# Gate in PSUM, row-tiled scores, last-stage weights loaded last, casts behind the gated row's copy, dummies dealt anew

## The chip, the cores and the metric

The kernel runs on the 8 cores of one Trainium2 chip, each core on its own 32 of the 256 tokens of each of 4 batch entries. The metric is the device time of the slowest core in microseconds, the median of several runs.

## The reference, cut to what matters

Two layers, each an attention and a feed-forward block, each with a residual and a layer norm in front (`_layernorm`). Cut to the formulas:

```
# layer 0 attention (2 heads of 128): scores summed over the batch, masked, floored; W * Y is the gated row
Q, K, V = x Wh, ctx Wh, ctx Wh
A = max(|sum_b (Q K^T / sqrt(128)) * Dn|, 1);  O = A V;  Y = groupnorm(O)
x = x + (relu(x wg) * Y) wo
# layer 0 FFN: 2 shared units and 16 experts of 176, top 6 of softmax(x gate_w^T)
x = x + shared(x) + sum_e c_e * (silu(x w13g_e) * (x w13u_e)) w2_e
# layer 1 attention: the 32 rows of a core are the channels of one head, length 256
x = x + gamma * softmax(q k^T / sqrt(32)) v         # per batch entry b
# layer 1 FFN (704 wide): activations and weights rounded to 8-bit steps by row
q(v) = clip(round(v / s), -127, 127) * s,  s = max(max|v| / 127, 1e-8)
y = (silu(q(x) q(w_gate)^T) * (q(x) q(w_up)^T));  x = x + q(y) q(w_down)^T
```

## The kernel before, in words

One launch, written for the five engines with semaphores by hand; each engine runs its own list in order, so the order of the lines is the schedule. The 128 partitions of a core are its 4 x 32 tokens (batch entry b in rows 32b to 32b+31), the free dimension is 256.

*Start* (up to L913): attention of layer 0. Its last part is the gated row `wy`, turned on TensorE (`turn_tokens(WYT_PS, ...)`, L903), copied out by ScalarE (half 0, L762) and VectorE (half 1, L531), multiplied with `wo` (L908), normed (L490 to L496), turned again, and split into `xt_hi` (L765) and `xt_lo` (L539).

*Experts* (L919 to L988): 18 units of 176, `up(e)` (L929: six products), the gate and up halves in one of 5 PSUM banks, `silu` on ScalarE (L774), `hidden` on VectorE (L564), `turn_hidden` (L944), `hidden_copy` (L574), `down(e)` (L954), all into `ACC`. `up` runs up to 5 units ahead. The up weights come as f32 (`up_raw`, 12 buffers), are cast on ScalarE to fp32r (`high_weights`, L707) and their rest is formed on GpSimd (`low_weights`, L436), both in `WBUFS` = 6 buffers; a product needs both (`w_lo`). The router (`gate_top`, `gate_weights`, L542 to L557) works on VectorE with one exponential on ScalarE (L767).

*Transfers*: all issued by SyncE in one queue (L359 to L405): small inputs, `up_weights(k)`, whose issue waits for a free `up_raw` buffer from k = 12 on, five pieces of `down_w` (`down_weights(i)`, five chunks of 128 hidden rows each; unit 11, the twelfth, is the first to read chunk 15, in piece 3), `w1n`, `w2n`, the keys in four parts and the values.

*Weights of the last FFN*: `weight_rows` takes row maxima on VectorE (L584) at steps `ROWS_AT` of the experts, `weight_scales` makes scales and inverses (L589, L590), ScalarE multiplies and rounds (`scale_weights`, L734), TensorE turns them (`turn_weights`, L961), ScalarE copies them out as bf16 (L713). The scales themselves are turned at unit 17 (L940), copied (L572), written to DRAM (L403) and read back broadcast to all partitions as `sw_b` (L405), which L664 and L693 read.

*Tail* (L991 on): five early weight turns, `warm(WARM_LN3, 1)`, scores (L1001: 8 products with all 128 partitions as contraction, the keys of b standing in a `[128, 4, 256]` tile that is zero elsewhere), `maximum` (L613), `exponential` (L791), `inverse_sums` (L619), probabilities of b = 0 to 2 scaled on GpSimd (L468), of b = 3 on VectorE (L637), turned (L1008, L1030), copied out (L623, L796, L804, L641), `values3` (L1017), late weight turns, ten dummies, quantization (L647 to L656), turn (L1046), copy (L811), gate and up products (L1054), L664, silu (L817), L474 and L669, quantization of the hidden row (L672 to L686), turn (L1064), down product (L1072), output.

`warm(n, b)` (L826 to L829) issues n products of zeros into a bank that nobody reads: dummies that keep TensorE at work. They stand in its list in front of the wait they are meant to fill, so they delay what stands behind them if they end after that wait.

GpSimd's `inverse_deviation` (L423) makes 1/sqrt(var + eps) of a norm by two instructions (L428, L429).

Of the kernel before, what the change touches and what calls it, by code (L numbers as in the profile page):

```python
# [40 lines left out]
WBUFS = 6  # L41
# [8 lines left out]
WARM_LN3 = 4  # L50
WARM_QUANT = 10
WARM_HIDDEN = 16
WARM_TURN = 2
SCALES_TURN = 17
# [4 lines left out]
SCALE3 = 1.0 / float(np.sqrt(np.float32(R)))  # L59
# [41 lines left out]
def program(nc, x, consts, ctx_t, wh, wh_t, wg, wo, gn, moe_first, moe_up, moe_down, w1, w2, ctx_own, ctx_own_t, out):  # L101
    with ExitStack() as stack:
# [14 lines left out]
        ident_b = sb("ident_b", [P, P], BF16)  # L117
        half = sb("half", [P, 1])
# [45 lines left out]
        rest = sb("rest", [P, E + GUARDS])  # L164
        chosen = sb("chosen", [P, E])
        wsum = sb("wsum", [P, 1])
# [16 lines left out]
        sw_max = sb("sw_max", [P, QROWS])  # L183
# [7 lines left out]
        keys = sb("keys", [P, B, S])  # L191
# [7 lines left out]
        xq = sb("xq", [P, D], BF16)  # L199
# [18 lines left out]
        keys_zeroed = sem("keys_zeroed")  # L218
        keys_scaled = sem("keys_scaled")
# [52 lines left out]
        sw_ready = sem("sw_ready")  # L272
        sw_copied = sem("sw_copied")
        w_scaled4 = sem("w_scaled4")
# [17 lines left out]
        xq_ready = sem("xq_ready")  # L292
# [7 lines left out]
        h4_ready = sem("h4_ready")  # L300
        hm_ready = sem("hm_ready")
# [14 lines left out]
        LOGITS, SWT_PS = GU[0][:, UP:FIRST], HT_PS[SCALES_TURN % 2][0:QROWS, 2 * P:3 * P]  # L316
# [10 lines left out]
        def bf16_blocks(b, n):  # L327
            return b[:, 0:n * P // 2].bitcast(BF16).rearrange("p (c q) -> p c q", c=n)


# [3 lines left out]
        ROWS_AT = [9, 10, 11, 12, 14, 15]  # L334
# [23 lines left out]
        def _(sp):  # L358
# [30 lines left out]
            sp.dma_start(w1n[:], w1).then_inc(w1_in, 16)  # L389
            for k in range(15, UNITS):  # L390
                up_weights(k)
            down_weights(3)
            sp.dma_start(w2n[:], w2).then_inc(w2_in, 16)
            down_weights(4)
            sp.wait_ge(keys_zeroed, 1)
            for b in range(B):
                rows = slice(b * R, (b + 1) * R)
                sp.dma_start(keys[rows, b, :], ctx_own[rows, :]).then_inc(keys_in, 16)
            sp.dma_start(vals_t[:], ctx_own_t).then_inc(vals_in, 16)
# [13 lines left out]
        def _(pool):  # L413
# [714 lines left out]
```

## Time and profile before

| | us |
|---|---|
| three runs | 89.39, 88.99, 90.51 (median 89.39) |
| the profiled execution | 89.27 |
| its cores' spans | 85.2, 85.0, 85.9, 85.4, 85.3, 87.5, 87.4, 85.8 |
| busy: PE, PEld, DVE, ACT, POOL | 77.8, 56.9, 44.3, 48.5, 41.5 |

PE is TensorE, PEld its weight loads, DVE VectorE, ACT ScalarE, POOL GpSimd, SP SyncE. Times are microseconds from the start of a core's span unless marked ns; L12 is line 12 of the kernel before.

### The profile page before, as it was taken

Reading aid. Unit: us, or ns where it says so; the run is one execution under the profiler, and the core shown is the slowest. Engines: PE = TensorE matmul, PEld = TensorE weight load, DVE = VectorE, ACT = ScalarE, POOL = GpSimd, SP = SyncE. Lnnn points to the kernel's source line nnn. Section 1 sums busy time; section 2 is a strip of 40 time slices with the busy share of each in tenths; the row PEclk is TensorE's granted clock in tenths of the full one; section 3 lists DMA queues with packets and bytes.
Section 4 is the critical chain, followed back from the end, with each engine's and each line's share of the span. In section 5 each row is a group of like instructions: output and inputs, shape, how many; then the busy total and the mean of one; then the engine's idle time right before and its main releaser. Section 6 shows DMA issues by size and latency. Waiting matters only on the chain.

```text
span 87.4 us, 1400 instructions; the slowest of 8 cores (85.0 to 87.5 us)
## 1 busy us (share of the span) xinstructions
PE 77.8 (89%) x470; PEld 56.9 (65%) x473; DVE 44.3 (51%) x118; ACT 48.5 (56%) x103; POOL 41.5 (47%) x50
## 2 busy tenths in 40 slices
PE   4999899973999999999999599898999999999750
PEld 1254589721579989999999475667888458354330
DVE  1401023461445658233699958754238828279640
ACT  6011066537216899455686069998939898222200
POOL 6230001999999089999999922000305703012020
PEclk9999999999999999999999999999999999999999
DMA  1969999999999999999999830000920000000001
GB/s 39 114 136 321 293 325 321 321 313 276 305 294 356 323 330 289 339 303 322 333 329 314 282 113 10 0 0 11 286 104 0 0 0 0 0 0 0 0 0 60
DMA packets 5552, 15.65 MB, mean 179 GB/s; under 512 B 669, under 2 KB 1578, under 8 KB 5418
## 3 DMA queue, kind: packets, MB, share of 16 engines
q1 hardware_dynamic: 5546, 15.57, 58.9%
q8 instruction: 3, 0.05, 0.3%
q14 instruction: 3, 0.02, 0.1%
HBM read 15.43 MB, written 0.14 MB: 178 GB/s over the span
## 4 chain that ended last, share of the span: by engine, by line
PE 36%; DMA 31%; DVE 16%; POOL 6%; issue 4%; SPq 4%; ACT 1%; DVEq 0%
DMA w1n<-w_dram 22%; DMA arena<-ctx_t_dram 9%; PE bank L961 4%; PE bank L954 4%; PE bank L1001 4%; PE bank L829 4%; POOL up_lo L436 4%; DVE sw L589 4%; PE bank L862 3%; DVE sw_max L584 3%; PE bank L1008 3%; DVE arena L664 2%; PE bank L929 2%; DVE hid L564 2%; PE bank L944 2%
## 5 line engine op out<-in xcount | busy, mean ns | idle before, releaser
L436 POOL TENSOR_TENSOR up_lo<-up_raw,up_hi 128x704 fp32r<-128x704 f32 (+1 forms) x18 | 29.9, 1694 | 11.4 <-ACT up_hi L707 11.4
L829 PE MATMUL bank<-zeros_b 128*128 128x512 bf16 x60 | 16.6, 413 | 1.3 <-DVE zeros_b L503 1.2
L707 ACT CAST up_hi<-up_raw 128x704 fp32r<-128x704 f32 (+1 forms) x18 | 14.0, 778 | 2.1 <-DMA up_raw<-moe_up_dram 1.9
L954 PE MATMUL bank<-down_w,hid_t 128*128 128x256 f32 x50 | 13.8, 388 | 1.3 <-DMA down_w<-moe_down_dram 1.0
L929 PE MATMUL bank<-up_hi,xt_hi 128*128 128x352 f32 (+1 forms) x36 | 11.0, 387 | 0.0
L829 PEld LDWEIGHTS bank<-zeros_b 128*128 128x128 bf16 x63 | 6.4, 104 | 7.0 <-DVE zeros_b L503 1.2
L954 PEld LDWEIGHTS bank<-down_w,hid_t 128*128 128x128 f32 x50 | 8.3, 189 | 2.9 <-issue 1.2
L774 ACT ACTIVATE sg<-bank,rstd 128x176 f32<-128x176 f32 x18 | 7.2, 406 | 5.3 <-PE bank L929 5.0
L574 DVE COPY hid_t<-bank 128x128 f32<-128x128 f32 (+1 forms) x18 | 6.1, 336 | 6.4 <-PE bank L944 6.4
L929 PE MATMUL bank<-up_hi,xt_lo 128*128 128x352 f32 (+1 forms) x36 | 8.8, 325 | 0.0
L929 PE MATMUL bank<-up_lo,xt_hi 128*128 128x352 f32 (+1 forms) x36 | 8.7, 323 | 0.0
L564 DVE SCALAR_TENSOR_TENSOR hid<-bank,comb,sg 128x176 f32<-128x176 f32 x16 | 6.3, 392 | 2.1 <-ACT sg L774 2.1
L929 PEld LDWEIGHTS bank<-up_hi,xt_hi 128*128 128x128 f32 x36 | 6.4, 189 | 1.0 <-ACT xt_hi L765 0.3
L428 POOL TENSOR_SCALAR veps<-mv 128x1 f32<-128x1 f32 x5 | 1.1, 221 | 12.3 <-DVE mv L491 12.1
L734 ACT ACTIVATE w1n<-w1n,isw 128x256 f32<-128x256 f32 x11 | 4.7, 501 | 3.3 <-DVE isw L590 3.3
L929 PEld LDWEIGHTS bank<-up_lo,xt_hi 128*128 128x128 f32 x36 | 6.3, 188 | 0.0
L929 PEld LDWEIGHTS bank<-up_hi,xt_lo 128*128 128x128 f32 x36 | 6.3, 188 | 0.0
L944 PE MATMUL bank<-cst,hid 128*128 128x128 f32 x25 | 5.6, 281 | 0.6 <-DVE hid L564 0.5
L490 DVE BATCH_NORM_STATS2 bn<-bank 128x6 f32<-128x256 f32 x4 | 1.7, 432 | 6.2 <-PE bank L908 2.6
L468 POOL TENSOR_SCALAR arena<-arena,rsums 128x256 f32<-128x256 f32 x6 | 2.8, 479 | 4.4 <-DVE rsums L619 4.4
L944 PEld LDWEIGHTS bank<-cst,hid 128*128 128x128 f32 x25 | 3.3, 140 | 2.3 <-DVE hid L564 2.0
L862 PE MATMUL bank<-arena 128*128 128x128 f32 x32 | 4.3, 284 | 0.3 <-DMA arena<-wh_dram 0.3
(150 smaller groups left out, 118.4 us busy)
## 6 DMA issues: line engine op xcount, KB each, us to landing
up_raw<-moe_up_dram SPq DMA_DIRECT2D x17, 352.0 KB, 14.8
down_w<-moe_down_dram SPq DMA_DIRECT2D x5, 640.0 KB, 17.4
w1n<-w_dram SPq DMA_DIRECT2D x1, 1408.0 KB, 19.2
arena<-ctx_t_dram SPq DMA_DIRECT2D x2, 512.0 KB, 7.2
sw_b<-sw_dram SPq DMA_DIRECT2D x1, 832.0 KB, 5.4
w2n<-w_dram SPq DMA_DIRECT2D x1, 704.0 KB, 22.2
up_raw<-moe_first_dram SPq DMA_DIRECT2D x1, 368.0 KB, 9.1
arena<-wg_dram SPq DMA_DIRECT2D x1, 256.0 KB, 8.1
```

The source lines that it names most:

```text
L436: nc.gpsimd.tensor_tensor(up_lo[:, k % WBUFS, 0:w], up_raw[:, k % RAWS, 0:w], up_hi[:, k % WBUFS, 0:w].bitcast(F32), ALU.subtract).then_in ...
L564: nc.vector.scalar_tensor_tensor(out=out_cols, in0=g[:, EI:UP], scalar=share, in1=sg[:, e % 2, :], op0=ALU.mult, op1=ALU.mult).then_inc(hi ...
L574: nc.vector.tensor_copy(hid_t[:, e % HTS, 0:w], HT_PS[e % 2][:, 0:w]).then_inc(hid_copied, 1)
L589: link(nc.vector.tensor_scalar(sw[:, a:b], sw_max[:, a:b], 1.0 / QMAX, QEPS, ALU.mult, ALU.max))
L707: nc.scalar.copy(up_hi[:, k % WBUFS, 0:w], up_raw[:, k % RAWS, 0:w]).then_inc(w_hi, 1)
L734: nc.scalar.activation(src[:, r, :], src[:, r, :], ACT.Copy, bias=MAGIC, scale=isw[:, c:c + 1]).then_inc(w_scaled4, 1)
L774: nc.scalar.activation(sg[:, e % 2, :], GU[e % GUS][:, 0:EI], ACT.Silu, scale=rstd[:, 2:3]).then_inc(silu_done, 1)
L829: mm(bank[b][:], zeros_b[:, 0:P], zeros_b[:], start=True, stop=True)
L862: last = mm(V_PS[h][pair][:, o:o + HD], ctxt[:, h, t:t + P], wh_s[:, h, :], start=True, stop=True)
L929: last = mm(GU[e % GUS][:, 0:n], a[:, c, :], w[:, e % WBUFS, c * n:(c + 1) * n], start=k == 0, stop=k == 3 * KD - 1)
L944: last = nc.tensor.transpose(HT_PS[e % 2][:, o:o + P], hid[:, j * P:(j + 1) * P], ident)
L954: last = mm(ACC, hid_t[:, e % HTS, o:o + P], down_w[:, j, :], start=False, stop=j == CH - 1)
```

## The change

What it does, by part:

- The router's `rest`, `chosen`, `wsum` lie in PSUM (bank 5) instead of SBUF.
- The casts: `WBUFS` 8; ScalarE does casts 1 and 2, then the copy of `wyt`, casts 3 and 4, then `xt_hi`, casts 5 and 6, then the exponential; cast e+6 behind silu(e). The product `ACC <- xres` moves behind `up(4)`.
- Transfers: `w1n` behind the up weights 15 to 17; `w2n` last of all; the keys as one `[128, 256]` transfer, no zeroing and no scaling of them (the factor goes into the norm's deviation).
- Weights of the last FFN: maxima of `w1n` at steps 11 to 14, of `w2n` behind the last `hidden_copy` and behind `statistics(3)`; inverses by a reduction and a reciprocal in two groups; rows 0 to 5 scaled by ScalarE, 6 to 10 and `w2n` by GpSimd, `w2n` after `inverse_deviation` of the third norm and ahead of the probabilities. The scales are turned behind the scores and copied out behind `maximum(3)`.
- Scores: 8 products with the 32 partitions of b as contraction, order q, then b; b = 0 and 1 of q = 1 in banks 6 and 4; maxima of b = 0 and 1 by halves.
- Values: all four b in one go, behind all copies.
- Quantization of the last FFN's input: the floor `floor4` by GpSimd ahead of the deviation; one pass `xm` with the rounding constant, turned as f32 and un-biased by ScalarE's copy. A maximum's guard of the hidden row on GpSimd.
- Dummies: `WARM_LN3` 4 to 1, new `WARM_SCORES` 5, one each behind the turns of b = 0 and 1, `WARM_QUANT` 10 to 4.

The diff, cut:

```diff
-WBUFS = 6
+WBUFS = 8
-WARM_LN3 = 4
-WARM_QUANT = 10
+WARM_LN3 = 1
+WARM_SCORES = 5
+WARM_QUANT = 4
...
+        rest, chosen, wsum = bank[5][:, D:D + E + GUARDS], bank[5][:, D + 32:D + 32 + E], bank[5][:, D + 64:D + 65]
+        SCORES = [[S_BANK[b][:, q * S:(q + 1) * S] for q in range(ST)] for b in range(B)]
+        SCORES[0][1], SCORES[1][1] = bank[6][:, 0:S], bank[4][:, 0:S]
-        ROWS_AT = [9, 10, 11, 12, 14, 15]
+        ROWS_AT = [11, 12, 13, 14]
+        SCALE_GROUPS = [range(0, 6), range(6, R1)]
...
-            sp.dma_start(w1n[:], w1).then_inc(w1_in, 16)
             for k in range(15, UNITS):
                 up_weights(k)
+            sp.dma_start(w1n[:], w1).then_inc(w1_in, 16)
             down_weights(3)
+            down_weights(4)
+            sp.dma_start(keys[:], ctx_own).then_inc(keys_in, 16)
+            sp.dma_start(vals_t[:], ctx_own_t).then_inc(vals_in, 16)
             sp.dma_start(w2n[:], w2).then_inc(w2_in, 16)
-            down_weights(4)
-            sp.wait_ge(keys_zeroed, 1)
...
+            a, b = SCALE_GROUPS[1].start, SCALE_GROUPS[1].stop
+            pool.wait_ge(inverses_ready, 2)
+            link(nc.gpsimd.tensor_scalar(isw[:, a:b], sw_inv[:, a:b], QMAX, 0.0, ALU.mult, ALU.add))
+            for r in SCALE_GROUPS[1]:
+                nc.gpsimd.tensor_scalar(w1n[:, r, :], w1n[:, r, :], isw[:, r:r + 1], MAGIC, ALU.mult, ALU.add).then_inc(w_scaled_pool, 1)
+
             inverse_deviation()
+            pool.wait_ge(isw_low_ready, 1)
+            for c in range(KD):
+                nc.gpsimd.tensor_scalar(w2n[:, c, :], w2n[:, c, :], isw[:, R1 + c:R1 + c + 1], MAGIC,
+                                        ALU.mult, ALU.add).then_inc(w_scaled_pool, 1)
             for b in range(B - 1):
                 pool.wait_ge(rsum_ready, b + 1)
...
+            pool.wait_ge(var_ready, NORMS)
+            link(nc.gpsimd.tensor_scalar(veps4[:, 0:1], mv[:, 4, 1:2], LN_EPS, QEPS * QEPS, ALU.add, ALU.mult))
+            nc.gpsimd.tensor_tensor(floor4[:], veps4[:, 0:1], half[:, 1:2], ALU.pow).then_inc(floor4_ready, 1)
             inverse_deviation()
...
-            def weight_scales(a, b):
+            def weight_inverses(rows):
+                a, b = rows[0], rows[-1] + 1
                 dve.wait_ge(vstep, n[0])
-                link(nc.vector.tensor_scalar(sw[:, a:b], sw_max[:, a:b], 1.0 / QMAX, QEPS, ALU.mult, ALU.max))
-                nc.vector.reciprocal(isw[:, a:b], sw[:, a:b]).then_inc(sw_ready, 1)
+                link(nc.vector.tensor_reduce(sw_top[:, a:b], sw_max[:, a:b, :], AX.X, ALU.max))
+                nc.vector.reciprocal(sw_inv[:, a:b], sw_top[:, a:b]).then_inc(inverses_ready, 1)
...
+            weight_rows(PIECES[W1_PIECES][2])
             dve.wait_ge(down_done, UNITS)
             statistics(3, ACC)
+            weight_rows(PIECES[W1_PIECES + 1][2])
             norm(3, ACC).then_inc(xn3_ready, 1)
...
-            maximum(0)
-            maximum(1)
+            for b in range(2):
+                for q in range(ST):
+                    half_maximum(b, q)
             inverse_sums(0)
             maximum(2)
             inverse_sums(1)
             maximum(3)
+            dve.wait_ge(sw_turned, 1)
+            nc.vector.tensor_copy(sw_rows[:], SWT_PS).then_inc(sw_copied, 1)
...
+            dve.wait_ge(floor4_ready, 1)
+            link(nc.vector.tensor_scalar(sx[:, 3:4], sx[:, 0:1], 1.0 / QMAX, floor4[:], ALU.mult, ALU.max))
+            link(nc.vector.reciprocal(sx[:, 2:3], sx[:, 3:4]))
+            nc.vector.tensor_scalar(xm[:], xn[:], sx[:, 2:3], MAGIC, ALU.mult, ALU.add).then_inc(xm_ready, 1)
...
-            for k in range(1, 5):
+            for k in range(1, 3):
                 high_weights(k)
             act.wait_ge(wyt_done, 1)
             nc.scalar.copy(wyt[:, 0, :], WYT_PS[0]).then_inc(wyt_copied, 1)
-            high_weights(5)
+            high_weights(3)
+            high_weights(4)
             act.wait_ge(x2t_done, 1)
             nc.scalar.copy(xt_hi[:], XT_PS.rearrange("p (c q) -> p c q", c=KD)).then_inc(x2_hi, 1)
+            high_weights(5)
+            high_weights(6)
...
-            pe.wait_ge(keys_scaled, 1)
-            for b in range(B):
-                if b >= 2:
-                    pe.wait_ge(wq_copied, b - 1)
-                for q in range(ST):
-                    last = mm(S_BANK[b][:, q * S:(q + 1) * S], xn[:, q * P:(q + 1) * P], keys[:, b, :], start=True, stop=True)
-                last.then_inc(s_done, 1)
+            pe.wait_ge(keys_in, 16)
+            for q in range(ST):
+                pe.wait_ge(wq_copied, 2 * q + 2)
+                for b in range(B):
+                    rows = slice(b * R, (b + 1) * R)
+                    last = mm(SCORES[b][q], xn[rows, q * P:(q + 1) * P], keys[rows, :], start=True, stop=True)
+                    if (b, q) == (0, 0):
+                        last.then_inc(s_done, 1)
+            last.then_inc(s_done, 1)
...
+            pe.wait_ge(isw_low_ready, 1)
+            nc.tensor.transpose(SWT_PS, sw[:], ident).then_inc(sw_turned, 1)
             pe.wait_ge(x3_copied, 1)
+            warm(WARM_SCORES, 0)
+            pe.wait_ge(exp_done, 2 * ST)
...
-            pe.wait_ge(xq_ready, 1)
+            pe.wait_ge(xm_ready, 1)
             for c in range(KD):
-                last = nc.tensor.transpose(bf16_blocks(XQT_PS, KD)[:, c, :], xq[:, c * P:(c + 1) * P], ident_b[:])
+                last = nc.tensor.transpose(XQT_PS[:, c * P:(c + 1) * P], xm[:, c * P:(c + 1) * P], ident)
```

## Rows read from the trace of the kernel before

**Rows 1.** The view of the cores: span and mean granted clock.

```profile
core 5: 87.5 us, clock 0.980
```

**Rows 2.** The chain of waits of core 5: start, length, what.

```profile
22.16 1.56 PE bank L908 x4
23.72 2.53 PE bank L829 x6
...
26.93 5.13 PE bank L929 x30
...
50.32 0.43 PE bank L954 x2
...
60.68 2.18 PE bank L961 x20
...
63.73 3.45 PE bank L1001 x16
...
70.54 1.57 PE bank L1017 x16
...
73.79 2.16 PE bank L829 x10
```

**Rows 3.** The chain of waits of core 0.

```profile
9.83 1.13 PE bank L873 x16
...
28.07 20.69 DMA down_w<-moe_down_dram
...
58.39 2.18 PE bank L961 x20
```

**Rows 4.** Core 6: the instruction that issues down_weights(3), and its landing.

```profile
L375 SPq DMA_DIRECT2D down_w<-moe_down_dram x1: 717/717/717, 28.6 to 28.6; - x1
...
DMA to landing us min/median/max: 20.8/20.8/20.8
```

**Rows 5.** Core 5: timeline of VectorE and ScalarE; two windows (busy, PEclk, DMA, GB/s).

```profile
20.26 0.29 DVE L531 COPY wyt<-bank 128x128 f32<-128x128 f32 x1 [0.53 <-PE bank L843]
...
21.07 0.78 ACT L707 CAST up_hi<-up_raw 128x704 fp32r<-128x704 f32 x1 [1.90 <-DMA up_raw<-moe_up_dram]
...
20.00:23.00 3.00, 1.49 (x7) 0.96 (x6) 0.29 (x1) 1.62 (x3) 3.00 (x3) 0.94 0.97 286
23.00:26.00 3.00, 3.00 (x8) 1.11 (x7) 1.43 (x4) 0.00 (x0) 2.46 (x4) 0.50 1.00 315
```

**Rows 6.** L553 on core 3, L589 on core 6 (min/median/max ns); w1n in core 6's chain.

```profile
L553 DVE TENSOR_TENSOR chosen<-score,rest x1: 1404/1404/1404, 26.6 to 26.6; 128x16 f32<-128x16 f32 x1
...
L589 DVE TENSOR_SCALAR sw<-sw_max x2: 168/1671/3174, 47.6 to 55.6; 128x11 f32<-128x11 f32 x1, 128x2 f32<-128x2 f32 x1
...
23.45 19.18 DMA w1n<-w_dram
```

**Rows 7.** Timeline of core 5 in the tail.

```profile
58.89 0.28 DVE L572 COPY sw_rows<-bank 13x128 f32<-13x128 f32 x1 [0.62 <-PE bank L944]
...
60.56 0.35 SPq L405 DMA_DIRECT2D sw_b<-sw_dram  x1
...
64.63 0.69 DVE L613 TENSOR_REDUCE nmx<-bank 128x2 f32<-128x512 f32 x1 [1.70 <-PE bank L1001]
...
66.68 2.77 POOL L468 TENSOR_SCALAR arena<-arena,rsums 128x256 f32<-128x256 f32 x6 [4.41 <-DVE rsums L619]
...
68.33 0.67 DVE L623 COPY arena<-bank 128x512 f32<-128x512 f32 x1
...
69.69 0.35 DVE L637 TENSOR_SCALAR arena<-arena,rsums 128x256 f32<-128x256 f32 x1
...
73.18 0.55 POOL L429 TENSOR_TENSOR rstd<-veps,half 128x1 f32<-128x1 f32 x1
...
77.18 1.07 DVE L664 SCALAR_TENSOR_TENSOR arena<-bank,sx,sw_b 128x352 f32<-128x352 f32 x2 [2.10 <-PE bank L1054]
```

**Rows 8.** Core 5: DMA issues, KB each, us to landing.

```profile
sw_b<-sw_dram SPq DMA_DIRECT2D x1, 832.0 KB, 6.2
```

More of the change, by code:

```diff
@@ L116, in program @@
         fold = cst[:, C_FOLD:C_DEC]
[L117 to L118 removed]
+        half = sb("half", [P, 2])
         zeros_b = sb("zeros_b", [P, 512], BF16)
@@ L269, in program @@
         down_done = sem("down_done")
-        sw_ready = sem("sw_ready")
+        guards_ready = sem("guards_ready")
+        inverses_ready = sem("inverses_ready")
+        isw_ready = sem("isw_ready")
+        sw_ready = [sem(f"sw_ready{i}") for i in range(2)]
+        isw_low_ready = sem("isw_low_ready")
+        sw_turned = sem("sw_turned")
         sw_copied = sem("sw_copied")
-        w_scaled4 = sem("w_scaled4")
+        w_scaled_act = sem("w_scaled_act")
+        w_scaled_pool = sem("w_scaled_pool")
         wq_turned = sem("wq_turned")
@@ L726, in turned_weights, with inverse_scales, scale_rows @@
                 last.then_inc(wq_copied, 1)
-            def scale_weights(i):
-                src, rows, cols = PIECES[i]
-                act.wait_ge(sw_ready, 1 if src is w1n else 2)
-                for r, c in zip(range(rows.start, rows.stop), cols):
-                    nc.scalar.activation(src[:, r, :], src[:, r, :], ACT.Copy, bias=MAGIC, scale=isw[:, c:c + 1]).then_inc(w_scaled4, 1)
-            SCALE_AT = [13, 14, 15, 15, 16, 17]
+            def inverse_scales():
+                b = SCALE_GROUPS[0].stop
+                act.wait_ge(inverses_ready, 1)
+                nc.scalar.activation(isw[:, 0:b], sw_inv[:, 0:b], ACT.Copy, scale=QMAX).then_inc(isw_ready, 1)
+                act.wait_ge(isw_ready, 1)
+            def scale_rows(rows):
+                for r in rows:
+                    nc.scalar.activation(w1n[:, r, :], w1n[:, r, :], ACT.Copy, bias=MAGIC, scale=isw[:, r:r + 1]).then_inc(w_scaled_act, 1)
+            SCALE_AT = {13: range(0, 1), 14: range(1, 3), 15: range(3, 5), 16: range(5, 6)}
             act.wait_ge(consts_ready, 1)
@@ L957, in turn_weights @@
             def turn_weights(i):
-                pe.wait_ge(w_scaled4, min(W1_TURNS[i].stop, R1) if i < len(W1_TURNS) else QROWS)
+                first = SCALE_GROUPS[1].start
+                if i < len(W1_TURNS) and W1_TURNS[i].stop <= first:
+                    pe.wait_ge(w_scaled_act, W1_TURNS[i].stop)
+                elif i < len(W1_TURNS):
+                    pe.wait_ge(w_scaled_pool, W1_TURNS[i].stop - first)
+                else:
+                    pe.wait_ge(w_scaled_pool, QROWS - first)
                 for j, (src, rows) in enumerate(turn_blocks(i)):
@@ L968, in _ @@
                 if s == GUS - 1:
+                    pe.wait_ge(x2_copied, 1)
+                    mm(ACC, ident, xres[:], start=True, stop=False)
                     turn_hidden(0)
@@ L1032, in _ @@
             pe.wait_ge(vals_scaled, 1)
-            pe.wait_ge(prob_copied[0], 1)
-            pe.wait_ge(prob_copied[1], 1)
-            values3((0, 1))
             pe.wait_ge(prob_copied[0], 2)
             pe.wait_ge(prob_copied[1], 3)
-            values3((2, 3))
+            for l in range(ST):
+                for b in range(B):
+                    rows = slice(b * R, (b + 1) * R)
+                    last = mm(PV_PS[rows, :], vals_t[:, l, rows], prob_t[:, b, l, :], start=False, stop=l == ST - 1)
+            last.then_inc(pv_done, 1)
             for i in range(EARLY_TURNS, TURNS):
```

130 lines of the change are left out of this document (56 added, 74 removed).

## Prediction

> **What bounds the kernel now.** I read the cores first, then the chain of waits of several cores, then single instructions in order of time, and the landings of transfers last. The profiled execution took 89.27 us, its slowest core spans 87.5 us [rows 1], so 1.8 us lie around the span; the median of the three runs is 89.39, 0.1 above the profiled one.
>
> The chain of core 5 [rows 2] has three parts. (a) The start: core 5 begins the experts (first L929) only at 26.93. (b) The experts: from there TensorE is nearly always busy, until the last L954 ends at 60.68. I call that moment T; all later times are given as T plus something, and the tail behind it is 87.5 - 60.68 = 26.8. (c) The tail: early turns of weights 2.18, four dummies, scores 3.45 from T+3.05 (63.73), softmax and its turns, values 1.57, late turns, ten dummies 2.16, then the last FFN.
>
> The reader should see one more thing, because it decides how much (a) and (b) can give: on core 0 the chain runs through a transfer. The fourth piece of down_w (down_weights(3)) is issued at 28.07 and lands 20.69 later, at 48.8, and T follows at 58.39, 9.6 after it [rows 3]. On core 6 it is issued at 28.6 and lands 20.8 later, at 49.4 [rows 4].
>
> **Part 1: casts behind the gated row's copy.** On core 5 VectorE copies its half of wyt at 20.26, but ScalarE sits in a cast that waits 1.90 us for up_raw, and copies its own half after it [rows 5]; L908 starts at 22.16 instead of about 20.6 (20.26 + 0.29 + 0.05). TensorE is idle meanwhile, and its granted clock is then 0.50 from 23 to 26, the 1.2 GHz level [rows 5]. The change puts only casts 1 and 2 ahead of the copy, so L908 starts at 20.6: 1.5 gained. If the clock stays at 2.4 GHz, the six dummies behind it take 1.3 (ten take 2.16 at full clock) in place of 2.53, and L908 some 0.3 less (my estimate, from its 1.56 there, part of it at the low clock): experts start at 20.6 + (26.93 - 22.16) - 1.55 = 23.8 instead of 26.93. Casts 5 and 6 come ahead of the gate's exponential, which keeps GpSimd in work while ScalarE waits for the gate.
>
> **Part 2: gate in PSUM, scales by reductions.** The subtraction L553 has 16 columns, yet takes 1.40 on core 3, and L589 with 11 columns takes 3.17 on core 6 [rows 6], both while GpSimd runs its long subtractions. The same instruction can take 0.17 (the shorter L589), so 0 to 1.2 goes at the gate and 0 to 3.0 at the scales. The Trainium skill ("GPSIMD Engine Reference", Key points) says that GpSimd shares its SBUF interfaces with VectorE and contends with instructions in a 2-port mode or with two SBUF inputs; the trace agrees, L589 3.17 us. By that rule a PSUM operand at the gate and a reduction at the scales avoid it; with or without the rule the sum stays, as part 3 shows what waits behind it.
>
> **Part 3: what is late next in the experts.** On core 5 the twelfth down product, the first that reads the fourth piece of down_w, starts at 50.32, 23.4 after the experts' start [rows 2]. From 23.8 it would be wanted at 47.2. But w1n moves behind three up transfers, and nothing leaves the queue ahead of the fourth piece of down_w: w1n, three up pieces and down_w(3) are the same bytes in another order, behind a queue some 20 us deep. So it lands at 48 to 49.4 again, and TensorE waits there. That eats most of parts 1 and 2. Behind it stand 9.6 [rows 3], less the turn of the scales (0.11, as one of the twenty early turns in 2.18) and the 0.28 of sw_rows L572 ahead of the last hid_t copy [rows 7]: 9.2. w1n itself lands three pieces (3 x 0.36 MB at the 315 GB/s of rows 5, 3.4 us) later than at 42.6 (23.45 + 19.18 [rows 6]), but its maxima move from experts 9 to 12 to experts 11 to 14, and an expert takes 1.9 on average (33.75 / 18), so 3.8 later; where the experts themselves run earlier, VectorE waits, and the VectorE wait that this makes lies beside TensorE's wait for down_w. ScalarE loses seven of 13 scalings and the pass over keys; it is seldom last here, so I count that as 0. The slowest core is then core 6: T = 49.4 + 9.2 = 58.6, against 60.68. Gain 2.1. Bounds: 0.5 (the transfer later by 1, the w1n chain ending last) to 3.4.
>
> w2n is last in the queue. Its two maxima stand behind the last hid_t copy and between statistics and norm. Each reads 704 columns, about 0.9 at L613's pace of 0.69 for 512. The first lies in VectorE's wait for the last down products (sw_rows is copied at 58.89, T is 60.68), the second in its wait for GpSimd's deviation (two instructions, one of them 0.55 [rows 7]). With that cover gone each costs 0.9.
>
> **Part 4: scores.** Four dummies become one: scores start at T+2.4 instead of T+3.05. Now eight 256-column products, two records each, run one behind the other, 3.45. In 32-row tiles of contraction they would overlap. The trace has no row tiles, but column tiles: L873 has the same 16 records of 256 columns, and they span 1.13 on core 0 [rows 3]. Bounds: 1.1 to 3.45; I take 1.2, the nearest row being the tiled one. The Trainium skill ("TensorE: Matmul & The Clock Gate", practical table, small-K matmuls) gives 3.07x for four row tiles, an estimate of 3.45 / 3.07 = 1.12, by which the sum would be under 0.1 lower.
>
> Then the softmax: first maximum over 256 instead of 512 columns at T+2.9 (L613 now T+3.95), and the first exponential behind it at T+3.35. But VectorE is then the bound: the second half maximum waits for all scores, T+3.65; three halves at 0.35 make 4.7, inverse (0.2) 4.9, full maximum (0.7) 5.6, inverse 5.8, full maximum 6.5, sw_rows (0.28) 6.8, inverse 7.0; with its small gaps 7.1. From the copy L623 at 68.33 to the end of the last L637 at 70.04 it needs 1.71 today, so T+8.8 to 8.9, where it is T+9.36 now. GpSimd has a new job in front of the probabilities: two w2n rows of 704 columns. Six L468 of 256 columns take 2.77, 0.46 each, so 1.3 for 704 and 2.6 together (bounds 0.9, if width were free, to 3.4, a third above the pace of L468). It starts at T+2.8, ends T+5.4, where its first probability starts at T+6.0 now (66.68); six take 2.77, so T+8.2. VectorE, not GpSimd, is last. Gain 0.5. Values wait for all copies and run four-wide: 0.45 + 1.1 against 1.57, nothing gained. Values end at T+10.9 (now T+11.4). Bounds of the part: -1.0 to +1.2.
>
> **Part 5: quantization.** Today ten dummies hold TensorE until 75.95 (73.79 + 2.16 [rows 2]), T+15.3, and the turn ends at 76.06, 3.95 behind the values' end. After: four dummies. Floor by GpSimd 1.65 behind the values' end (as rstd now: 73.73 - 72.11 [rows 7]), then scale and inverse (0.2 each) and one pass (0.4): xm ready 2.5 behind it; turns and dummies end 2.54 behind it (73.79 - 72.11 = 1.68, and 0.86). If the pass waits for GpSimd's second power (0.55), 2.95. The turn ends at +2.85 to +3.2 in place of +3.95. I take 0.9 gained (0.6 to 1.1). GpSimd's part of sh saves 0.1.
>
> The scales' way through DRAM now starts at T+7.0. Its cost: 1.7 from L572 (58.89) to the issue of the second transfer (60.56), 6.2 to its landing on core 5 [rows 7, 8], so T+14.9; needed by the first L664, at T+16.5 today, T+15.1 after. Cover 0.2, but other cores have shorter landings.
>
> **The sum.** T 58.6, tail 26.8 - 0.5 - 0.9 - 0.1 = 25.3, span 83.9, plus 1.8: **85.7 us**, 4.1% under the median shown.
>
> **Rivals.**
> *The scores don't overlap.* For it: no row tiles in this trace. Against: the column tiles. The second score block would then need all eight products, T+5.9; four maxima end near T+7.1, VectorE's chain behind them ends 1.0 later than today, not 0.5 earlier. That is 1.4 more: 87.1.
> *The scales come late:* w1n lands late and its maxima and scalings, or the DRAM trip, end last. A wait of 1.0: 86.7.
> *The transfer comes earlier:* the fourth down_w piece lands 1.5 earlier than in this execution (core 5 read it without waiting at 50.32 [rows 2], so its landing there isn't seen), TensorE goes on: 84.2.
> *The other side: the clock.* Dummies are cut from 4 to 1 and from 10 to 4 and scores shrink by 2.2. Mechanism: between the scores and the last FFN TensorE is more idle, and the grant falls to 1.2 GHz, as after 20 to 23 on core 5, where it was busy 1.49 of 3.00 [rows 5]. Price: path work in the tail behind the scores is, as an estimate, turns 2.3, values 1.1, late turns 1.7, dummies 1.3 and some 2.5 in the FFN, about 9 us, doubled: 94. It decides from 3.7 us on, that is if the low level lasts over about 40% of that work. Against it: five dummies behind the scores and two between turns are new. The Trainium skill ("TensorE: Matmul & The Clock Gate", Part 1) says idle time throttles the array to half; rows 5 agree.
> *It doesn't do what it says:* VectorE's waits for GpSimd stay, as other operand sets still collide; 87.0.
>
> **Chances.** Forecast 0.60 (own range 84.4 to 87.0), scores 0.09, late scales 0.10, earlier transfer 0.10, waits stay 0.06, clock 0.05. Range 84.0 to 87.6. 2% (87.6) is about what a measurement of this kernel can tell: faster by more 0.86, within 0.09, slower 0.05.
>
> **What would show it.** Experts' starts on all cores at 23.2 to 24.2; L553 near 0.2 everywhere; no POOL gap at the seventh subtraction; TensorE waiting for down_w at 48 to 49.4; T near 57.5 to 58.6 on all cores; the scores' 16 records within 1.3; first exponential at T+3.4; L664 at about T+15.1; tail 25.3. Wrong if T stays near 60, if the scores' span is over 2, or if the granted clock in the tail drops below 0.9 for 3 us.

## The result, and the profile after

The changed kernel took 84.3 us (84.29 in the profiled run, 84.31 in the other one compared, while two more took 85.68 and 90.63); on another chip, in six runs, the median was 84.4. The ratio to the kernel before is 0.9446, 95% interval 0.9331 to 0.9562, and on the second chip 0.9434 (0.9382 to 0.9487): 5.5% faster. The forecast was 85.7, in a range of 84.0 to 87.6. Some executions are longer because the cores of one die are granted a lower clock (0.87 on cores 2 and 3 in the run of 90.63, and 0.93 to 0.97 on cores 0 to 3 of the chip of the first four experiments, the kernel before included), so times here are those of undisturbed runs, and those four experiments are compared by cores 4 to 7.

The view of the cores after; [rows 1] is its line of before:

```profile
core 1: 82.4 us, clock 0.991
...
core 4: 82.5 us, clock 0.992
core 5: 81.2 us, clock 0.994
```

The chain of waits of core 4 after, from the issue of the fourth down_w piece to the gate product (start, length, what), answers to [rows 2 to 4]. L982 was L954, L995 was L961, L1036 was L1001, L1074 was L1017, L862 was L829:

```profile
28.46 20.36 DMA down_w<-moe_down_dram
48.82 0.14 issue
48.96 0.67 PE bank L982 x2
...
56.52 1.15 PE bank L982 x4
57.69 0.44 DVE bn L507
...
59.98 0.71 PE bank L1036 x5
60.71 0.43 DVE nmx L637
61.17 1.97 ACT arena L823 x8
63.18 0.70 PE bank L1057 x2
...
66.02 0.45 PE bank L1066 x2
66.50 0.44 DVE arena L671
66.94 0.09 issue
67.03 1.11 PE bank L1074 x16
...
70.27 0.37 DVE xm L683
70.68 0.44 PE bank L1083 x2
71.12 0.43 PE bank L862 x2
71.55 0.13 issue
71.69 0.47 PE bank L1091 x2
72.28 2.07 DVE arena L693 x4
```

Read it against the forecast. The piece of down_w lands at 48.8, TensorE waits for it, and the experts end (T) at 57.67 (the first instruction behind them, L507, is at 57.69). The chains of six of the eight cores run through this transfer. Core 0 never waits for it, and core 5 loses no more than 0.2 to it. Over the eight cores the piece lands at 46.7 to 48.8 and T is 55.9 to 57.7. On the seven cores other than core 0, T is 8.83 or 8.84 behind the landing; on core 0 it is 32.08 behind the core's first up product. The first score is at T+2.3, the first maximum at T+3.0, the values end at T+10.45, the turn of the quantized row begins at T+13.0, and 82.5 - 57.7 = 24.8 is the tail.

Two lines of the timelines of core 4 show the side effects. The first is from GpSimd's, the second from VectorE's; a bracket, where there is one, gives the idle time ahead and what ended it:

```profile
24.05 23.21 POOL L439 TENSOR_TENSOR up_lo<-up_raw,up_hi 128x704 fp32r<-128x704 f32 x14
...
25.84 0.18 DVE L570 TENSOR_TENSOR bank<-score,bank 128x16 f32<-128x16 f32 x1
```

GpSimd now subtracts fourteen times without a pause, 1.66 each, and the gate's subtraction (L553 before, 1.40 in [rows 6]) takes 0.18. It takes 0.17 or 0.18 on all eight cores, and the pause ahead of the seventh subtraction (2.64 or more on every core before) is gone on all of them.

### The profile page after: what moved, and what is told of

Read it like the earlier page. It is cut to its first block, busy times and chain, and to the rows that moved or that the text cites. A ratio compares the mean times of both kernels' runs of the same rounds, so it can differ in the third digit from the quotient of the medians.

```text
span 82.4 us, 1399 instructions; the slowest of 8 cores (80.7 to 82.5 us)
## 1 busy us (share of the span) xinstructions
PE 73.3 (89%) x471; PEld 55.2 (67%) x471; DVE 41.5 (50%) x120; ACT 44.0 (53%) x97; POOL 45.6 (55%) x61
## 4 chain that ended last, share of the span: by engine, by line
PE 41%; DMA 28%; POOL 14%; DVE 8%; ACT 3%; issue 2%; SPq 1%; DVEq 0%
DMA down_w<-moe_down_dram 23%; POOL up_lo L439 10%; PE bank L862 6%; PE bank L982 5%; PE bank L995 5%; PE bank L895 5%; DMA arena<-wh_t_dram 5%; PE bank L960 4%; DVE arena L693 3%; ACT arena L823 2%; PE bank L1045 2%; PE bank L869 1%; PE bank L1109 1%; POOL rstd L432 1%; PE bank L1074 1%
## 5 line engine op out<-in xcount | busy, mean ns | idle before, releaser
L862 PE MATMUL bank<-zeros_b 128*128 128x512 bf16 x61 | 17.9, 422 | 1.2 <-DVE zeros_b L520 1.2
L982 PE MATMUL bank<-down_w,hid_t 128*128 128x256 f32 x50 | 13.6, 383 | 0.6 <-DMA down_w<-moe_down_dram 0.5
L589 DVE COPY hid_t<-bank 128x128 f32<-128x128 f32 (+1 forms) x18 | 6.1, 339 | 9.5 <-PE bank L972 9.3
L862 PEld LDWEIGHTS bank<-zeros_b 128*128 128x128 bf16 x61 | 6.5, 107 | 6.5 <-issue 1.3
L982 PEld LDWEIGHTS bank<-down_w,hid_t 128*128 128x128 f32 x50 | 8.3, 190 | 1.8 <-DVE hid_t L589 1.2
L895 PEld LDWEIGHTS bank<-arena 128*128 128x128 f32 x32 | 3.9, 192 | 0.6 <-issue 0.4
L601 DVE TENSOR_REDUCE sw_max<-w1n 128x3 f32<-128x768 f32 (+1 forms) x4 | 3.5, 881 | 1.4 <-DMA w1n<-w_dram 1.4
L737 ACT ACTIVATE w1q<-bank 128x512 bf16<-128x512 f32 (+1 forms) x6 | 2.9, 572 | 2.0 <-PE bank L995 2.0
```

Source lines behind the costliest of these rows:

```text
L589: nc.vector.tensor_copy(hid_t[:, e % HTS, 0:w], HT_PS[e % 2][:, 0:w]).then_inc(hid_copied, 1)
L601: nc.vector.tensor_reduce(sw_max[:, a:b, 0], w, AX.X, ALU.max, apply_absolute_value=True).then_inc(vstep, 1)
L862: mm(bank[b][:], zeros_b[:, 0:P], zeros_b[:], start=True, stop=True)
L895: last = mm(V_PS[h][pair][:, o:o + HD], ctxt[:, h, t:t + P], wh_s[:, h, :], start=True, stop=True)
L982: last = mm(ACC, hid_t[:, e % HTS, o:o + P], down_w[:, j, :], start=False, stop=j == CH - 1)
```

## The experiments

**What sets the end of the experts.** The changed kernel unaltered (after_again) and three variants ran on one chip.

> The changed kernel unaltered, as the neighbour of the next three on one chip. Expected 84.3 us, within 0.4 us of its first timing, with the last down product of the slowest core ending at 57.2 to 58.0 us and six or so of the eight cores waiting for the fourth piece of down_w.

```diff
-            sp.dma_start(w1n[:], w1).then_inc(w1_in, 16)
             down_weights(3)
+            sp.dma_start(w1n[:], w1).then_inc(w1_in, 16)
             down_weights(4)
```

> The changed kernel with the fourth piece of down_w issued ahead of w1n instead of behind it. Theory (the landing of that piece at 46.7 to 48.8 us bounds the experts, and w1n's only helps if it is there when VectorE's maxima pass wants it): the piece lands 5 us or more earlier and PE never waits for it, but w1n lands at about 48.8, and VectorE, which stands in the maxima pass of step 11 from 43.7 us on, holds up all later hidden rows; that wait grows from 2.1 to about 5 us, so the experts end at about 58.8 instead of 57.66 us, and the time is 84.8 to 86.5 us. Rival (only the landing of the down weights counts, the maxima pass has slack): experts end at 56.8 us and the time falls to 83.2 to 83.7 us. Second rival (the order of issue doesn't set the order of landing): nothing moves, 84.3 us.

down_first_late has this edit on top (pass_late has one step less in each list, without the moved transfer):

```diff
-        ROWS_AT = [11, 12, 13, 14]
+        ROWS_AT = [13, 14, 15, 16]
-            for rows, s in zip(SCALE_GROUPS, (12, 14)):
+            for rows, s in zip(SCALE_GROUPS, (14, 16)):
-            SCALE_AT = {13: range(0, 1), 14: range(1, 3), 15: range(3, 5), 16: range(5, 6)}
+            SCALE_AT = {15: range(0, 2), 16: range(2, 4), 17: range(4, 6)}
```

> As the kernel before, with the maxima passes over w1n put two steps later (steps 13 to 16 instead of 11 to 14) and the scaling behind them. Theory (landing bound): neither VectorE nor PE waits for a transfer; each core takes its own pace, 32.1 us from its first up product (as the two cores of the changed kernel that never waited), so the experts end at 55.9 to 56.8 us, the slowest core 0.8 to 1.1 us earlier, and the time is 83.2 to 83.7 us. Rival (the later scaling of w1n on GpSimd and ScalarE is then late for the early turns and the scores): the experts end earlier, but the first score starts over 2.8 us behind the end of the last down product instead of 2.32 us, and the time stays at 84.0 to 84.6 us. Rival (a core's own pace is the bound anyway): within 0.2 us of the changed kernel.

> The changed kernel with the maxima passes one step later (12 to 15), the transfers in their order. Theory (the fourth piece of down_w bounds the end): VectorE's wait of 2.1 us for w1n and PE's of 0.5 us at 47.1 us go, the wait for down_w at 48.96 grows by as much, and the experts end within 0.2 us of where they did, 84.2 to 84.5 us. Rival (the wait for w1n is what costs): experts end 0.5 us earlier, 83.8 us.

Measured, as the mean span of cores 4 to 7 over the executions: the kernel before 86.5, after_again 81.6, down_first 84.1, down_first_late 81.6, pass_late 81.6. Three executions of over 120 us are left out, two of the kernel before and one of down_first. The time of after_again was 86.3 and not 84.3, since cores 0 to 3 set it.

In down_first the order of issue did set the order of landing: on core 7 the piece of down_w lands at 43.2 instead of 47.3, and w1n at 48.6 instead of 45.7. VectorE waits for w1n in its maxima pass, and TensorE waits for the hidden rows that stand behind the pass. The timeline of VectorE on core 7 of down_first:

```profile
48.66 0.95 DVE L601 TENSOR_REDUCE sw_max<-w1n 128x3 f32<-128x768 f32 x1 [4.43 <-DMA w1n<-w_dram]
```

and that of TensorE, same core:

```profile
49.98 0.33 PE L972 MATMUL bank<-cst,hid 128*128 128x128 f32 x1 [2.88 <-DVE hid L581]
```

The mechanism is the theory's, the price 2.5 us and not the 0.5 to 2.2 expected. With the passes one step later and the transfers in their order (pass_late) the wait for the piece of down_w is all that is left on TensorE of core 6, and the mean span of the cores is the same:

```profile
47.83 0.67 PE L982 MATMUL bank<-down_w,hid_t 128*128 128x256 f32 x2 [1.38 <-DMA down_w<-moe_down_dram]
```

So the wait for w1n costs nothing by itself, which is what the theory said. down_first_late missed: no core waits for down_w, scores still start at T+2.33, yet nothing is gained. On core 7 the experts take 32.84 us from the first up product, where after_again took 32.08. All of these 0.76 us arise in the last experts, between 50.6 and 53.9 us, where VectorE's maxima and inverses now lie: VectorE is busy 5.7 of the 6 us from 48 to 54, and TensorE's turns and down products come later and later, with a wait of 0.16 for a hidden row at the end (0.43 and 0.17 on core 6). So VectorE is the new bound there by the trace; no run tried it apart. Both transfers are wanted at about the same time, and either of them whole in front makes the other late.

**Splitting w1n.** If the two transfers are wanted in turn, they should land in turn.

```diff
-            sp.dma_start(w1n[:], w1).then_inc(w1_in, 16)
+            sp.dma_start(w1n[:, 0:6, :], w1[:, 0:6, :]).then_inc(w1_in, 16)
             down_weights(3)
+            sp.dma_start(w1n[:, 6:R1, :], w1[:, 6:R1, :]).then_inc(w1b_in, 16)
...
+                if 6 in rows:
+                    dve.wait_ge(w1b_in, 16)
```

> The changed kernel with w1n loaded in two transfers: its rows 0 to 5, then the fourth piece of down_w, then its rows 6 to 10. Theory (what bounds the end of the experts is that w1n and that piece are both wanted at 45 to 49 us and the piece is last in the queue): the first part lands at about 44.5 us, the piece at 47.0 to 47.5 instead of 48.8 in the cores where it was latest, the second part at about 48.8, when VectorE wants it in step 13. PE's wait of 1.5 us at 47.4 us shrinks to 0.3 or nothing; experts of the slowest core end at 56.5 to 56.9 instead of 57.65 us, the time is 83.3 to 83.7 us on a chip at full clock; on a throttled die nothing changes. Rival (two smaller transfers land no earlier, or the second part comes late for step 13): as the changed kernel, within 0.2 us.

> The changed kernel unaltered, as the neighbour of the next three on one chip. Expected 84.3 us on a die at full clock; in the cores that never wait for down_w 32.08 us from the first up product to the end of the experts, 32.6 to 34.5 us in the others, the rest 24.8 us.

> The kernel w1n_split once more, beside the changed kernel on one chip. Theory: nearly every core takes 32.08 us for the experts, the mean span of the cores is 0.8 to 1.0 us shorter than the changed kernel's and the time 0.3 to 1.0 us shorter, as the slowest core is now the one that starts its experts last. Rival (the earlier 84.07 us of this kernel and 84.3 us of the changed one differ by their chips): same time and same spans within 0.2 us.

The first runs gave 84.07 (ratio to before 0.9392, 0.9332 to 0.9451), which alone doesn't tell it from the changed kernel. Beside it on one chip it is 83.65 against 84.40; the runs lie at 83.19 to 83.95 and 83.67 to 84.76, and the ratios to before are 0.9352 (0.9306 to 0.9397) and 0.9434 (0.9382 to 0.9487). The medians differ by 0.9%, the intervals of the ratios overlap a little, and only one of the six runs of the changed kernel lies inside the range of the other's. The piece of down_w lands at 44.3 to 46.6, and in the profiled execution the experts of the eight cores take 32.08 to 32.33 us, where the unaltered one took 32.08 to 33.69. The mean span falls by 0.5 (81.3 to 80.8), less than the 0.8 to 1.0 I expected, while the time falls by 0.75, inside the 0.3 to 1.0 expected. Two lines of the chain of core 5 of split_again show an unbroken stage, 56.09 - 24.01 = 32.08, without any transfer on the chain in between:

```profile
24.01 5.15 PE bank L964 x30
...
56.09 2.18 PE bank L999 x20
```

This version beats both kernels, by a little. What bounds its experts is TensorE itself.

**Part 1 undone.** WBUFS is 6 again, the third and fourth cast stand ahead of the gated row's copy and the fifth behind it, and later casts run four experts ahead instead of six.

```diff
-WBUFS = 8
+WBUFS = 6
-            for k in range(1, 3):
+            for k in range(1, 5):
                 high_weights(k)
             act.wait_ge(wyt_done, 1)
             nc.scalar.copy(wyt[:, 0, :], WYT_PS[0]).then_inc(wyt_copied, 1)
-            high_weights(3)
-            high_weights(4)
+            high_weights(5)
...
-            high_weights(5)
-            high_weights(6)
...
-                if 1 <= e < UNITS - 6:
-                    high_weights(e + 6)
+                if 2 <= e < UNITS - 4:
+                    high_weights(e + 4)
```

> The changed kernel with the casts of the up weights where they were: the fourth and fifth ahead of the gated row's copy, the sixth behind it, six buffers instead of eight. Theory (part 1 moves the start of the experts; the transfers bound the end in most cores, the core's own pace in those that start late): cores whose gated row came late start up to 3 us later, at up to 27 us, the others by 0.3 to 1.3 us; with 32.1 to 33 us of own pace the late ones end at 59.0 to 60.0, so the time is 85.6 to 87.3 us. GpSimd's subtractions show a gap at the seventh again. Rival (the landing of the down weights swallows the later start): experts end at 57.7 us, 84.3 us. Rival (the pace of GpSimd's 14 subtractions, 1.65 us each, counts, not the first product): as the theory, but each core's end moves with its first subtraction of the run, not with its first product.

Ratio to before 0.9474 (0.9392 to 0.9557), 85.2 us in the runs compared. Three of eight cores start their experts at 25.7 to 26.4, and the slowest ends them at 58.5. GpSimd's pause ahead of the seventh subtraction is back on all eight, 1.4 to 4.1 us long. On core 6 the old fault is back; from ScalarE's timeline:

```profile
20.54 0.78 ACT L731 CAST up_hi<-up_raw 128x704 fp32r<-128x704 f32 x1 [2.22 <-DMA up_raw<-moe_up_dram]
21.23 0.26 ACT L791 COPY wyt<-bank 128x128 f32<-128x128 f32 x1
```

and the windows of the same core (us, then busy time and count of PE, PEld, DVE, ACT and POOL, PEclk, DMA share, GB/s):

```profile
20.00:21.00 1.00, 0.00 (x0) 0.00 (x0) 0.00 (x0) 0.46 (x1) 1.00 (x1) 1.00 0.97 272
21.00:22.00 1.00, 0.37 (x2) 0.37 (x3) 0.00 (x0) 1.00 (x3) 1.00 (x2) 0.99 0.92 299
22.00:23.00 1.00, 1.00 (x4) 0.68 (x3) 0.00 (x0) 0.18 (x1) 1.00 (x1) 0.50 0.95 325
23.00:24.00 1.00, 1.00 (x4) 0.32 (x3) 0.59 (x2) 0.00 (x0) 0.07 (x1) 0.50 0.97 291
```

TensorE stands idle, and then its clock is granted at 0.50, as in [rows 5]. The landing doesn't swallow this in the late cores, as the swallowing rival had it, since such a core is bound by its own pace: the three take 32.07 to 32.09 from the first up product to T. The rival on GpSimd's pace falls too, as that pace is the same with pauses of 2.95 to 4.14. The theory's range of 85.6 to 87.3 was missed, by 0.4. The times alone don't tell this kernel from the changed one: the difference, some 0.4% in the ratios and from another chip, is inside the intervals. What part 1 is worth by itself in the changed kernel is read from the profiles, where the slowest core's T moved by 0.8.

**Part 1 alone, on the kernel before.** The same edit the other way round.

```diff
-WBUFS = 6
+WBUFS = 8
...
-                if 2 <= e < UNITS - 4:
-                    high_weights(e + 4)
+                if 1 <= e < UNITS - 6:
+                    high_weights(e + 6)
```

> The kernel before with part 1 of the change alone: the third and fourth casts behind the gated row's copy, the fifth and sixth behind the cast of the normalized row, eight buffers. Theory (part 1 takes up to 2 us and a fall of the clock from the start of the experts in the cores whose gated row is late, and the fourth piece of down_w then sets the end): no core starts its experts later than 25 us, no core has a mean clock under 0.985, the experts end at 58.2 to 59.5 us everywhere instead of up to 60.7, mean span 85.0 to 85.6 us, time 87.6 to 88.5 against 89.4 us. Rival (the landing hides all of the earlier start): within 0.3 us of the kernel before.

Theory and rival both fell: it is slower than before by about 1%, 90.6 against 89.5 in the runs compared, ratio 1.0123 (1.0057 to 1.0189). The starts are as predicted, 22.8 to 24.2, but the experts then take 37.0 to 38.2 us instead of 33.8 to 35.4, and in the profiled execution all eight have a mean clock of 0.98 or less. GpSimd's pause ahead of the seventh subtraction is gone, and VectorE's timeline on core 2 has what follows from that:

```profile
26.36 1.62 DVE L553 TENSOR_TENSOR chosen<-score,rest 128x16 f32<-128x16 f32 x1
28.01 0.17 DVE L554 TENSOR_REDUCE wsum<-chosen 128x1 f32<-128x16 f32 x1
28.21 1.39 DVE L555 SCALAR_TENSOR_TENSOR wsum_e<-zsum,wsum 128x1 f32<-128x1 f32 x1
29.64 0.16 DVE L556 RECIPROCAL rw<-wsum_e 128x1 f32<-128x1 f32 x1
29.84 1.41 DVE L557 TENSOR_SCALAR comb<-chosen,rw,rstd 128x16 f32<-128x16 f32 x1
```

Before, L555 took 0.16 and L557 0.29 or 0.30 on every core, and only L553 waited (0.18 to 1.40). Now three instructions wait on each of the eight cores, and TensorE of core 2 stands idle for 3.0 us until 31.74, ahead of the turn of the first hidden row.

**The gate in SBUF again,** on the kernel w1n_split, where no transfer hides anything.

```diff
-        rest, chosen, wsum = bank[5][:, D:D + E + GUARDS], bank[5][:, D + 32:D + 32 + E], bank[5][:, D + 64:D + 65]
+        rest, chosen, wsum = rest_s[:], chosen_s[:], wsum_s[:]      # three small SBUF tiles
```

> The kernel w1n_split with the gate's three small intermediates in SBUF again. Since nothing but PE's own pace is left in its experts (32.08 us), what the gate costs shows there. Theory (VectorE's small operations wait for memory that other engines and transfers use, 0.18 us becomes up to 1.4 us, but PE wants the first hidden row 1.0 us later than VectorE makes it): the subtraction of the gate takes 0.17 to 1.4 us by core, and the core's pace stays at 32.1 us where the delay is under 1.0 us and grows by at most 0.4 us where it is more; the time is within 0.2 us of w1n_split. Rival (the gate is on the path): each core's experts last longer by the whole of its delay, 0.3 to 1.2 us, and the time rises by 0.8 us.

88.4 us against 83.65: 4.7 us for three tiny tiles, ratio to before 0.9852 (0.9794 to 0.9910). Theory and rival had at most 0.8, so both missed. VectorE on core 6:

```profile
27.85 1.61 DVE L575 TENSOR_TENSOR chosen_s<-score,rest_s 128x16 f32<-128x16 f32 x1
29.50 0.17 DVE L576 TENSOR_REDUCE wsum_s<-chosen_s 128x1 f32<-128x16 f32 x1
29.70 1.40 DVE L577 SCALAR_TENSOR_TENSOR wsum_e<-zsum,wsum_s 128x1 f32<-128x1 f32 x1
31.13 0.16 DVE L578 RECIPROCAL rw<-wsum_e 128x1 f32<-128x1 f32 x1
31.33 1.40 DVE L579 TENSOR_SCALAR comb<-chosen_s,rw,rstd 128x16 f32<-128x16 f32 x1
```

GpSimd beside it, same core:

```profile
26.06 6.64 POOL L444 TENSOR_TENSOR up_lo<-up_raw,up_hi 128x704 fp32r<-128x704 f32 x4
```

Four subtractions of 1.66 end at 27.72, 29.38, 31.04 and 32.70. The three slow instructions end at 29.46, 31.10 and 32.73: each ends just behind a subtraction, and the next one of GpSimd's is already under way when VectorE asks again. The three take 4.4 instead of 0.6, so the first hidden row is 3.8 late and TensorE waits for it. The theory also named transfers as a cause of VectorE's waits; the rows show waits for GpSimd alone. From TensorE's timeline:

```profile
33.23 0.64 PE L979 MATMUL bank<-cst,hid 128*128 128x128 f32 x2 [2.57 <-DVE hid L586]
```

Behind that wait the clock falls; two windows of core 1 of the same kernel:

```profile
32.00:34.00 2.00, 2.00 (x8) 1.93 (x7) 0.96 (x4) 2.00 (x5) 1.56 (x1) 0.50 1.00 304
34.00:36.00 2.00, 2.00 (x12) 1.79 (x11) 0.59 (x2) 1.30 (x3) 2.00 (x3) 0.83 0.96 298
```

The experts last 36.4 to 36.7 us on seven cores (35.05 on core 0) instead of 32.1. Laid product by product beside a core that takes 32.08, core 6 is 2.7 late behind the wait and 4.6 late at 38 us, after the stretch at the low clock, and no more from there on: 2.7 is the wait, 1.9 the clock.

**The scores without row tiles.** Keys padded with zeros to 128 rows, four loads, full contractions; order and waits as in the changed kernel.

```diff
-                    last = mm(SCORES[b][q], xn[rows, q * P:(q + 1) * P], keys[rows, :], start=True, stop=True)
+                    last = mm(SCORES[b][q], xn[:, q * P:(q + 1) * P], keys[:, b, :], start=True, stop=True)
```

> The changed kernel with the scores as full contractions over 128 rows of keys padded with zeros (four loads instead of one), order and waits as they are. Theory (the four row groups overlap, as 1.15 us for eight products against 3.6 before said): the products last 3.0 to 3.6 us, the last ends 5.4 to 5.9 us behind the end of the experts instead of 3.48; the second maximum and all exponentials behind it move by 2.0 to 2.4 us, and so does the values' end (12.4 to 12.9 instead of 10.44 us behind), time 86.2 to 86.8 us. Rival (VectorE or GpSimd is the bound in between and takes most of it up): the values end by 0.3 to 1.0 us later, 84.6 to 85.3 us.

86.7 us, ratio 0.9666 (0.9604 to 0.9727), 2.3 us above the changed kernel: the theory. In the chain of core 2 (T 56.80) the products are 3.57 long:

```profile
59.20 3.57 PE bank L1040 x16
...
62.79 0.44 DVE nmx L642
63.25 1.49 ACT arena L828 x6
...
68.62 1.10 PE bank L1078 x16
```

The values end at T+12.9 instead of T+10.44, 2.45 later, with nothing in between to absorb it. That is 1.5 later than in the kernel before (T+11.43), so without row tiles the rest of the change would have lengthened this part of the tail.

**Without dummies in the tail.** WARM_LN3, WARM_SCORES and WARM_QUANT are 0, and those between the turned probabilities are gone. The dummies behind the quantized row (WARM_TURN, WARM_HIDDEN) stay.

> The changed kernel without any of its dummy products behind the experts up to the quantized row (those ahead of the scores, beside the exponentials, behind the turned probabilities, and the ones behind the turned weights of the last stage). Theory (they only keep the clock up, and nothing waits for them): if the clock stays, the time falls by 0 to 0.2 us. Rival (without them the granted clock falls to half in the tail): turned probabilities, values, turned weights and gate and up products, about 6 us of PE work on the path at full clock, take 2 to 5 us more, and the windows of the tail show a clock under 0.8; 86.5 to 89.5 us. This is the mechanism that stood for slower in the prediction.

85.3 us, ratio 0.9512 (0.9437 to 0.9587): about 0.9 above the changed kernel's two medians, far less than the 2 to 5 us of the rival, and not a gain. It ran on another chip than those (the kernel w1n_split took 84.07 on this chip and 83.65 on the other), and the intervals of the ratios overlap a little, so the size is uncertain. In the profiled execution five cores end the values at T+10.4 and keep their clock; cores 0, 4 and 6 end them at T+10.9 to T+11.3. Windows of core 4:

```profile
60.00:62.00 2.00, 0.17 (x1) 0.20 (x2) 1.84 (x7) 2.00 (x10) 1.47 (x4) 0.98 0.00 0
62.00:64.00 2.00, 2.00 (x8) 1.72 (x9) 0.98 (x4) 1.53 (x8) 1.84 (x5) 0.50 0.02 3
64.00:66.00 2.00, 1.94 (x12) 1.66 (x10) 1.40 (x6) 1.06 (x2) 0.00 (x0) 0.67 0.50 140
66.00:68.00 2.00, 1.48 (x20) 0.97 (x21) 0.75 (x2) 1.87 (x4) 0.00 (x0) 1.00 0.72 286
```

The mechanism is real on the cores whose clock falls: TensorE is busy 0.17 of the 2 us beside the exponentials, the granted clock is then 0.50, and it is back at 1.00 from 66. Why five cores keep theirs with a similar stretch (core 1 is busy 0.45 of those 2 us) no run shows. The loss is 0.5 to 0.9 us at the values' end, and the other five gain 0.03.

## Why the prediction held, and where it did not

The direction and most of the chain of reasons held; the sum was 1.4 us too high, by several terms, 0.9 in T and 0.5 in the tail, and one step was wrong in its reason.

*Part 1, the start of the experts.* 22.9 to 24.7 measured against 23.2 to 24.2 forecast, and no core's mean clock under 0.989. casts_back brings late starts and the low clock back. Right in kind, the spread a little wider. It doesn't take away every late start: in the profile of w1n_split, core 7 starts its experts at 27.16, because a load of the first stage landed only at 11.03.

*Part 2, the step that failed.* I wrote of the gate's wait that "with or without the rule the sum stays, as part 3 shows what waits behind it", and priced the gate at 0 to 1.2. That price came from a trace in which GpSimd paused at the seventh subtraction. Part 1 fills that pause, and then three of the gate's five operations wait for a subtraction, one after the other. TensorE's waits for transfers and their consequences in that stage are 1.5 and 0.5 us on core 4, so about 2 us can hide there, not 4; as an estimate from the paces, core 1, which starts at 24.70, would end its experts at 24.7 + 36.7 = 61.4 with the gate in SBUF, 3.7 behind the slowest core of now. The runs show that part 1 without the gate's move loses 1.2%, and that the gate's move is worth 4.7 us with part 1 in and the cover of the transfer taken away by the split. The two are not separate terms. What the gate's move gives with the casts where they were was not tried.

The scales, too, were not without effect on the sum. The forecast took the landing of core 6 (49.4) and set T 9.2 behind it, a distance from core 0. In the trace before, T of core 6 was 11.2 behind its landing, and its chain ran through w1n, the maxima and L589, not through down_w:

```profile
47.60 3.19 DVE sw L589
```

In the changed kernel the reduction and the reciprocal in its place take 0.17 and 0.19, and T of core 6 is 8.83 behind the landing. So the forecast for core 6 needed what part 2 does, though it called that indifferent. No run tried the scales apart.

The Trainium skill ("SBUF — State Buffer", Who interferes with whom) states the rule behind it: a VectorE instruction with two SBUF inputs and a GpSimd instruction that reads SBUF exclude each other, and whichever comes second waits for the whole of the first. The runs agree for the two gate instructions with both inputs in SBUF, which take 1.59 to 1.64 and 1.38 to 1.40 us, and 0.17 or 0.18 and 0.15 or 0.16 with one of them in PSUM. The third, L579, has one such input and takes 1.40 against 0.29 or 0.30; what makes it wait no run separates. I had cited this rule and then took its price from one meeting instead of counting the meetings.

*Part 3, the landing as the next bound.* Right in kind: six of eight chains run through it, pass_late shows the wait beside it to be free, and the split, which brings the piece forward by 2 us, takes it away. Two sizes were off: the latest landing was at 48.8, not 49.4, and T followed 8.8 behind it, not 9.2. Together T was 57.7, not 58.6, which is 0.9 of the 1.4. The landings did not stay at 48 to 49.4 but spread from 46.7 to 48.8, on six cores 0.5 to 2.1 earlier than before, and T was under 57 on six cores, where 57.5 to 58.6 was forecast for all. The queue is therefore not as fixed as the argument of the same bytes in another order had it; why it was quicker is open. A core that doesn't wait needs 32.08 us from start to T, where core 5 of before needed 33.75; I had counted 0.4 of this 1.7. The maxima of w2n and the scaling pass (1.56 us of VectorE for 11 columns on core 5 of before) left the last experts, and I count them as the likely cause; it was not tried apart.

*Part 4, the scores.* The overlap is as forecast: 1.15 us for the sixteen records of L1036, as with the column tiles of [rows 3], and 3.57 without. The rival for that case said 87.1, the run gave 86.7; that the two lie close is in part luck, as the rival added 1.4 to a forecast 1.4 too high, and the run shows 2.3. The end of the values moved by 1.0 (T+11.43 to T+10.45), not 0.5; this is the 0.5 of the tail. I had named VectorE as the bound and had its last scaling at T+8.8 to 8.9; it ended at T+8.3. After the first maximum the chain runs over ScalarE's exponentials, TensorE's turns and their dummies. GpSimd's two w2n rows took 1.68, not 2.6: I had scaled 0.46 us by the width, but 704 columns take 0.84.

*Part 5, the quantization.* xm was ready 2.5 behind the values' end and did not wait for the second power. The gate product starts 3.59 behind the values' end instead of 4.50: 0.9, the number forecast. This part was read from the two profiles and no run tried it apart. L693 (L664 before) starts at T+14.6, not T+15.1, from the shorter part 4. The scales landed at 70.4 and were wanted at 72.28, a cover of 1.9 and not 0.2, since the transfer took 4.9 on core 4 (4.4 to 6.0 over the cores) and not 6.2, and was issued earlier.

*The rivals.* "The transfer comes earlier" was in part true of the changed kernel itself (48.8 at the latest, not 49.4), and w1n_split made it true in full: 83.65 measured, 84.2 forecast. The clock rival had the right mechanism and a price of 9 us; with every dummy gone between the experts and the quantized row it costs about 0.9.

## What to carry to other kernels

When an edit makes one engine work without a pause, look again at every small instruction of the engine that it can hold up, here VectorE beside GpSimd: its waits must be counted under the new schedule, not read from the old trace. Two transfers that are wanted at the same moment should be cut and interleaved in the order of use; moving one of them whole in front of the other gained nothing here, or lost 2.5 us. A part of a change that is worth little or less than nothing alone can be what makes the next part pay, so parts that touch the same engines are priced together.

## What the runs showed of the hardware

Three VectorE instructions on 1 to 16 columns per partition cost 1.38 to 1.64 us each beside GpSimd instructions of 1.66 us, each ending 0.03 to 0.08 us behind one of GpSimd's on core 6; the same with an operand or result in PSUM take 0.15 to 0.30. TensorE, busy until then, stood idle there for 2.57 us on core 6 and 2.59 on core 1, and its granted clock was then 0.50 for some 3 us, on core 6 from 34.5 and on core 1 from 31.3. One of the three, L579, has only one wide input in SBUF and reads its two scalars from SBUF. The tail is the same from core to core: in every profile of the changed kernel the values end at T+10.44 or T+10.45, and all that varies is T, and 0.3 us at the very end.
